# A gated cross-attention model on one core: norms of samples 0 and 1 made inside the narrow attentions, a reordered lead-in, and first expert weights loaded one stage earlier

**Trace summary.** The page is one execution under the profiler, slowest core; times in us unless marked ns, Lnnn a source line. Parts: engine busy times, 40 slices in busy tenths (PEclk is TensorE's granted clock), DMA queues, the critical chain, the costliest instruction groups (busy, mean ns, idle before and its releaser), DMA issues. The chain is left out here.

```text
span 1400.4 us, 19205 instructions
## 1 busy us (share of the span) xinstructions
PE 1159.3 (83%) x6788; PEld 743.3 (53%) x6788; DVE 896.7 (64%) x2279; ACT 671.8 (48%) x1057; POOL 339.5 (24%) x311
## 2 busy tenths in 40 slices
PE   5897999975989888898896798887589979796894
PEld 3343788862444444444443365554466767574434
DVE  6744988986778657766743555444367654857646
ACT  3665545541566555564573366666132311433661
POOL 4212200000235324333434223444110000104112
PEclk9996999996799998998998678889779976796995
DMA  6212000007435334333400475330100000002011
GB/s 162 87 24 94 3 1 1 1 1 189 105 113 136 91 93 105 90 91 93 103 1 1 141 203 155 93 103 1 51 0 1 1 15 1 14 1 59 23 24 31
DMA packets 53038, 87.59 MB, mean 63 GB/s; under 512 B 10071, under 2 KB 16351, under 8 KB 52559
## 3 DMA queue, kind: packets, MB, share of 16 engines
q1 hardware_dynamic: 52287, 85.92, 22.8%
q10 hardware_dynamic: 656, 0.44, 0.1%
HBM read 51.59 MB, written 27.49 MB: 56 GB/s over the span
## 5 line engine op out<-in xcount | busy, mean ns | idle before, releaser
L1998 DVE TENSOR_REDUCE s_score_max<-banks 128x1 f32<-128x512 f32 x256 | 166.6, 685 | 88.4 <-PE banks L1657 88.1
L1853 ACT ACTIVATE s_weights<-banks 128x512 f32<-128x512 f32 x256 | 141.1, 595 | 130.1 <-PE banks L1675 129.5
L1657 PE MATMUL banks<-s_k_stack,s_q_stack 96*128 96x512 f32 x256 | 116.9, 467 | 39.9 <-DVE s_score_max L1998 21.6
L1954 POOL TENSOR_TENSOR s_masked<-s_weights,consts 128x512 f32<-128x512 f32 x64 | 82.1, 1283 | 234.6 <-ACT s_weights L1853 234.4
L1675 PE MATMUL banks<-s_q_stack,s_k_stack 104*128 104x512 f32 x256 | 117.4, 465 | 9.6 <-ACT s_q_stack L1844 4.4
L399 POOL TENSOR_TENSOR rstd<-var_eps,consts 128x4 f32<-128x4 f32 x28 | 29.6, 1057 | 314.4 <-DVE var_eps L391 308.7
L1675 PEld LDWEIGHTS banks<-s_q_stack,s_k_stack 104*128 104x128 f32 x256 | 50.6, 199 | 83.8 <-ACT s_weights L1853 55.6
L1657 PEld LDWEIGHTS banks<-s_k_stack,s_q_stack 96*128 96x128 f32 x256 | 53.6, 210 | 69.4 <-DVE s_score_max L1998 40.5
L1518 POOL TENSOR_TENSOR rstd<-var_eps,consts 128x4 f32<-128x4 f32 x24 | 24.3, 1013 | 270.2 <-DVE var_eps L1510 154.9
L1292 ACT ACTIVATE e_gate_silu<-e_gate_clipped 128x512 f32<-128x512 f32 x64 | 40.4, 631 | 68.8 <-DVE e_gate_clipped L1361 68.8
L1213 PEld LDWEIGHTS banks<-e_w,e_hidden 128*128 128x128 f32 x512 | 66.8, 194 | 8.3 <-issue 1.8
(11 more groups left out here) (420 smaller groups left out, 2993.6 us busy)
## 6 DMA issues: line engine op xcount, KB each, us to landing
s_q_stack<-qk_scratch SPq DMA_DIRECT2D x48, 256.0 KB, 4.0
s_k_stack<-qk_scratch SPq DMA_DIRECT2D x48, 256.0 KB, 6.3
w_q_stack<-qk_scratch SPq DMA_DIRECT2D x48, 256.0 KB, 4.3
qk_scratch<-w_q_parts SPq DMA_DIRECT2D x32, 256.0 KB, 2.4
qk_scratch<-normT_hi SPq DMA_DIRECT2D x26, 256.0 KB, 2.0
qk_scratch<-normT_lo SPq DMA_DIRECT2D x26, 256.0 KB, 2.3
L0x_q_stack<-L0x_q_parts SPq DMA_DIRECT2D x48, 64.0 KB, 2.0
qk_scratch<-s_weights SPq DMA_DIRECT2D x12, 256.0 KB, 3.6
```

The costliest lines, as they stand in the source:

```text
L1657: pe.matmul(bank, qs[0:STK, n % 3, lane, t * P:t * P + P], ks[0:STK, n % 3, lane, :], start=True, stop=True)\
L1853: a.activation(weights(i)[:, lane, :], bank, ACT.Exp, scale=scale).then_inc(b.A.free, 1)
L1954: g.tensor_tensor(pm[:, i % 2, :, :], weights(i)[:, :, kt * P:(kt + 1) * P], core.K("mask").unsqueeze(1).to_broadcast([P, 4, P]), ALU.mult ...
L1998: v.tensor_reduce(mx[:, n % 2, t, lane:lane + 1], bank, AX, ALU.max).then_inc(b.D.free, 1)
```

**Timings so far.**

| what | before |
| --- | --- |
| time, median of 3 runs | 1405.45 us |
| profiled execution, its own time | 1402.14 us |
| its span in the trace | 1400.4 us |
| TensorE matmul busy | 1159.3 us, 83% |
| VectorE busy | 896.7 us, 64% |
| ScalarE busy | 671.8 us, 48% |
| GpSimd busy | 339.5 us, 24% |

**Computes.**

```python
for l in range(4):
    x = x + tanh(g_xattn[l]) * xattn_l(layernorm(x), ctx)
    x = x + tanh(g_ffn[l]) * ffn_l(layernorm(x))
# xattn_0, xattn_3: 16 heads of 8 over 77 keys, out = softmax(q k^T / sqrt(8)) v @ Wo + bo   ("narrow")
# ffn_0:  8 experts of 256, top 2 of x @ gate_w; clipped gate: g * sigmoid(1.702 g) * (v + 1)
# xattn_1: causal self-attention, cross-attention and GELU parts;  ffn_1: 16 experts, top 4, and a shared one
# xattn_2: one head of 128;  ffn_2: three products with +-1 weights
# ffn_3:  real(ifft(fft(x) @ w)) + bias, here one product with a 128x128 matrix M
```

**Change tried.**

- `block_narrow` (layers 0 and 3) makes a second lead, `following`, for samples 0 and 1 of the next stage: statistics at steps 7 and 11, applied at 9 and 13, turned and split at 10 and 14. `block_experts0` and `block_last` build their lead with `ahead=2`, by which all its calls for samples 0 and 1 do nothing.
- The 12 transfers of the keys are split: head groups 0 to 2 on SyncE's queue (9), group 3 on ScalarE's (3).
- In layer 0's lead-in the key parts are made before the small weights are split; the constant of -0.5 is written by GpSimd and no longer loaded.
- The first two chunks of `w1` are loaded at the end of layer 0's attention into a buffer of the core. The experts begin with the gate logits, ahead of the hidden products; the low part of chunk 0 is made by VectorE, and the two sigmoids stand ahead of the first SiLU.

```diff
@@ -153,6 +153,8 @@
         self.wa = [self.sb(self.mem_a)("w_attn_" + k, [P, B_AT - A_AT], F32R) for k in ("lo", "hi")]
+        self.mem_e = ctx.enter_context(ExitStack())
+        self.e_raw = self.sb(self.mem_e)("w_first_raw", [P, 2, 4 * F0])
         self.half(0)
@@ -726,6 +728,7 @@
         lead = Lead(b, "lead", core.x, [b.R] * PAIR)
+        following = Lead(b, "next", core.x, [b.R] * PAIR)
         att = Attend(b, "att", "narrow", t, (D // H) ** -0.5)
@@ -773,6 +778,14 @@
         s_ones = b.sem("ones")
+
+        def keys(eng, ms):
+            b.R.done(eng, "k")
+            eng.wait_ge(s_ones, 1)
+            for m in ms:
+                for g, part in enumerate((0, 1, 0)):
+                    eng.dma_start(f32(t.kc[32 * g:32 * g + 32, :, m, :]), t.kp[32 * m:32 * m + 32, part, :, :])\
+                        .then_inc(s_kd, 16)
 
@@ -841,6 +854,8 @@
                     out(u - 1)
+                if i in (10, 14):
+                    following.tensor(pe, (i - 10) // 4)
                 if i == 8 and load:
@@ -874,13 +889,15 @@
                     a.dma_start(core.R(name), io["row"][:, at:at + D]).then_inc(s_row0, 16)
-                a.wait_ge(s_small, 16)
-                a.activation(core.wsmall[1][:, small], raw_small, ACT.Copy).then_inc(s_small_hi, 1)
                 a.wait_ge(s_col, 16)
-                a.activation(core.tg[:, :], core.col[:, COL["gx"][0]:COL["gx"][0] + 8], ACT.Tanh).then_inc(s_th, 1)
             bank = b.R.read(a, "k")
...
                          bias=core.Cc(L + "bk")).then_inc(s_khi, 1)
+            if load:
+                a.wait_ge(s_small, 16)
+                a.activation(core.wsmall[1][:, small], raw_small, ACT.Copy).then_inc(s_small_hi, 1)
+                a.activation(core.tg[:, :], core.col[:, COL["gx"][0]:COL["gx"][0] + 8], ACT.Tanh).then_inc(s_th, 1)
+            keys(a, (3,))
             lead.scalar_hi(a, 0)
@@ -915,6 +932,8 @@
                     query(u + 2)
+                if i in (10, 14):
+                    following.scalar_hi(a, (i - 10) // 4)
 
@@ -959,22 +978,24 @@
                 v.wait_ge(s_col, 16)
-                v.wait_ge(s_small_hi, 1)
-                v.tensor_tensor(core.wsmall[0][:, small], raw_small, f32(core.wsmall[1][:, small]),
-                                ALU.subtract).then_inc(s_small_lo, 1)
-                v.wait_ge(s_cst, 16)
-                v.tensor_copy(core.identb[:, :], core.K("ident")).then_inc(s_identb, 1)
-                v.wait_ge(s_th, 1)
-                v.wait_ge(s_row0, 32)
-                v.tensor_scalar(core.R("L0bo"), core.R("L0bo"), core.tg[:, 0:1], None, ALU.mult).then_inc(s_bo, 1)
             bank = b.R.read(v, "k")
...
             lead.vector_apply(v, 0)
+            if load:
+                v.wait_ge(s_small_hi, 1)
+                v.tensor_tensor(core.wsmall[0][:, small], raw_small, f32(core.wsmall[1][:, small]),
+                                ALU.subtract).then_inc(s_small_lo, 1)
             stats(1)
             lead.vector_lo(v, 0)
+            if load:
+                v.wait_ge(s_cst, 16)
+                v.tensor_copy(core.identb[:, :], core.K("ident")).then_inc(s_identb, 1)
+                v.wait_ge(s_th, 1)
+                v.wait_ge(s_row0, 32)
+                v.tensor_scalar(core.R("L0bo"), core.R("L0bo"), core.tg[:, 0:1], None, ALU.mult).then_inc(s_bo, 1)
             bank = b.D.read(v, "v")
@@ -1030,8 +1051,15 @@
                     query(u + 2)
+                if i in (10, 14):
+                    following.vector_lo(v, (i - 10) // 4)
                 if m == 2 and u:
                     out(u - 1)
+                if i in (7, 11):
+                    b.D.done(v, ("o", (i - 7) // 4))
+                    following.vector_stats(v, (i - 7) // 4)
+                if i in (9, 13):
+                    following.vector_apply(v, (i - 9) // 4)
                 if i == 7 and load:
@@ -1047,6 +1075,9 @@
             g.memset(f32(t.kc[:, :, :, :]), 1.0).then_inc(s_ones, 1)
+            if load:
+                g.memset(core.K("half"), -0.5).then_inc(s_half, 1)
+                g.wait_ge(s_half, 1)
 
@@ -1058,7 +1089,6 @@
                 g.memset(core.ones2[:, :], 1.0)
-                g.wait_ge(s_cst, 16)
             lead.gpsimd(g, 0)
@@ -1081,13 +1111,15 @@
                 att.newton(g, 4 * u + 3)
+                if u < 2:
+                    following.gpsimd(g, u)
 
...
                 sp.dma_start(core.ctxp[:, :, :], io["ctxT"]).then_inc(s_ctx, 16)
-                sp.dma_start(core.cst[:, :], io["cst"][:, 0:N_CST_KEPT]).then_inc(s_cst, 16)
+                sp.dma_start(core.cst[:, 0:CST["half"][0]], io["cst"][:, 0:CST["half"][0]]).then_inc(s_cst, 16)
                 for u in range(1, PAIR):
@@ -1103,12 +1135,7 @@
 
-            b.R.done(sp, "k")
-            sp.wait_ge(s_ones, 1)
-            for g, part in enumerate((0, 1, 0)):
-                for m in range(4):
-                    sp.dma_start(f32(t.kc[32 * g:32 * g + 32, :, m, :]), t.kp[32 * m:32 * m + 32, part, :, :])\
-                        .then_inc(s_kd, 16)
+            keys(sp, range(3))
             for u in range(PAIR):
@@ -1120,6 +1147,11 @@
                     more(u)
+            if load:
+                size = 4 * F0
+                for c in range(2):
+                    sp.dma_start(core.e_raw[:, c, :], core.io["w1"][:, size * c:size * c + size]).then_inc(s_first, 16)
+                sp.wait_ge(s_first, 32)
 
@@ -1128,7 +1160,7 @@
         sb = core.sb(mem, b.name + "_")
-        raw = sb("w1_raw", [P, 2, 4 * F0])
+        raw = core.e_raw
         wl = sb("w1_lo", [P, 2 * E0 * F0], F32R)
@@ -1145,9 +1177,10 @@
         part = sb("combine_part", [P, HALF * NT, E0])
-        lead = Lead(b, "lead", core.x, [b.D, b.D, b.S, b.S])
+        lead = Lead(b, "lead", core.x, [b.D, b.D, b.S, b.S], ahead=2)
         s_ld = [b.sem(f"load{i}") for i in range(3)]
         s_wh = b.sem("w_hi")
+        s_wl0 = b.sem("w_lo_first")
         s_wl = b.sem("w_lo")
@@ -1197,7 +1230,10 @@
                 if u == 0 and s == 0:
-                    pe.wait_ge(s_wl, e // 2 + 1)
+                    if e < 2:
+                        pe.wait_ge(s_wl0, 1)
+                    else:
+                        pe.wait_ge(s_wl, e // 2)
                 for what, ring in ((0, b.D), (1, b.A)):
@@ -1229,12 +1265,9 @@
             self_bank = [None]
-            lead.tensor(pe, 0)
-            lead.tensor(pe, 1)
-            lead.ready(pe, 0)
+            logits(0)
             hidden(0)
             hidden(1)
-            logits(0)
             hidden(2)
@@ -1263,7 +1296,8 @@
             def w_hi(c):
-                a.wait_ge(s_ld[c % 2], 16 * (c // 2 + 1))
+                if c >= 2:
+                    a.wait_ge(s_ld[c % 2], 16)
                 a.activation(wh[:, chunk(c)], raw[:, c % 2, :], ACT.Copy).then_inc(s_wh, 1)
@@ -1279,11 +1313,10 @@
             w_hi(0)
-            lead.scalar_hi(a, 0)
             w_hi(1)
-            lead.scalar_hi(a, 1)
             a.wait_ge(s_ld[2], 32)
             a.activation(w2[:, :, :], w2[:, :, :], ACT.Copy, scale=1.0 / 1.702).then_inc(s_w2, 1)
+            weights01(0)
             a.wait_ge(s_bv, 1)
@@ -1294,8 +1327,6 @@
                     w_hi(2 + j // 2)
-                if j == 1:
-                    weights01(0)
                 if j == 40:
@@ -1324,9 +1355,6 @@
 
-            lead.gpsimd(g, 0)
-            lead.gpsimd(g, 1)
-            w_lo(0)
             w_lo(1)
@@ -1400,18 +1428,14 @@
 
-            lead.vector_stats(v, 0)
-            lead.vector_stats(v, 1)
-            lead.vector_apply(v, 0)
-            lead.vector_apply(v, 1)
             v.tensor_scalar(bv[:, :, :], core.col[:, b1:b1 + 4 * E0].rearrange("p (e w s) -> p e w s", e=E0, w=2)[:, :, 1, :],
                             1.0, None, ALU.add).then_inc(s_bv, 1)
-            lead.vector_lo(v, 0)
-            lead.vector_lo(v, 1)
+            v.wait_ge(s_wh, 1)
+            v.tensor_tensor(wl[:, chunk(0)], raw[:, 0, :], f32(wh[:, chunk(0)]), ALU.subtract).then_inc(s_wl0, 1)
+            logits(0)
+            choose(0)
             clip(0)
             clip(1)
-            logits(0)
-            choose(0)
             for j in range(n_units + 3):
@@ -1442,14 +1466,14 @@
         def _(sp):
+            sp.dma_start(w2[:, :, :], core.io["w2"]).then_inc(s_ld[2], 16)
+            sp.dma_start(b2[:, :], core.io["b2"]).then_inc(s_ld[2], 16)
             for c in range(E0 // 2):
                 if c >= 2:
-                    sp.wait_ge(s_wl, c - 1)
-                sp.dma_start(raw[:, c % 2, :], core.io["w1"][:, chunk(c)]).then_inc(s_ld[c % 2], 16)
-                if c == 1:
-                    sp.dma_start(w2[:, :, :], core.io["w2"]).then_inc(s_ld[2], 16)
-                    sp.dma_start(b2[:, :], core.io["b2"]).then_inc(s_ld[2], 16)
+                    sp.wait_ge(s_wl0 if c == 2 else s_wl, 1)
+                    sp.dma_start(raw[:, c % 2, :], core.io["w1"][:, chunk(c)]).then_inc(s_ld[c % 2], 16)
```

(5 more changed lines are left out.)

**Outcome.** The kernel needs nearly the same time, 0.4% less.

The changed kernel takes 1395.28 us (median of 20 runs, 1388.34 to 1404.57) against 1402.12 us before (median of 20 runs, 1394.13 to 1407.96). The ratio is 0.996 with a 95% interval of 0.9943 to 0.9977: 5.6 us faster (3.2 to 8.0), less than half of the 13.5 us forecast. The medians lie 6.8 us apart; the ratio weighs all runs, and their means lie 5.8 us apart. The profiled execution took 1392.77 us, its span is 1391.0 us.

What follows compares the result with a forecast made beforehand. Chains of waits, not a busy engine, were taken to bind the kernel where the change acts. Lead-in -3, experts -6.5, last stage -6 and cost +2 sum to -13.5 us: 1405.45 becomes 1392, between 1384 and 1399.

Steps and rivals of the forecast that it cites:

- The likeliest outcome given: Whole kernel: faster by over 0.5%, chance 0.88; within 0.5% had 0.10 and slower 0.02.
- The rival by which VectorE's added work stands ahead of the score maxima: Both attentions: 3.3 us extra VectorE work per sample, all 13 us exposed; gains shrink to 10 us, time 1408; no separate chance.
- The prediction's 6.5 and 6 us for these two places: Layer 0's experts: 6.5 us kept once TensorE is full; last stage: 6 us gained by normalizing sample 3 near 1381.5 us.
- logits first and one table load less: Layer 0's experts: logits start near 126 us, hidden products near 131; without one ScalarE load, third SiLU moves from 146.5 to 140.
- 1 us for each, for eight transposes and disturbed steps: Cost in the two attentions: eight transposes per attention and disturbed steps, 1 us each, 2 in all.
- VectorE some 40 us free over the steps: Within the 16 steps TensorE is busy 88.37 of 96 us and VectorE has some 40 us free.
- The lead-in gave 1.1 us and not 3: Layer 0's lead-in: earlier keys free the queue near 13.5 us, queries are ready near 14.7; this gains 3 us.
- The keys were to start 2.5 us earlier: Layer 0's lead-in: key transfers start some 2.5 us earlier, in nine issues of 0.65 us.
- The queries' own chain was to be ready near 14.7 us: Layer 0's lead-in: the queries' own chain is ready near 14.7 us, after the queue is free near 13.5.
- That layer 3's lead-in gains nothing: Layer 3's lead-in: queue and queries were ready together before, so nothing is gained.

**Why the prediction was right in its direction and had more than twice the gain.**

The change made the kernel 5.6 us faster (ratio 0.996, 0.9943 to 0.9977). The forecast was 13.5 us, from 1405.45 to 1392 us; the measured median of 1395.28 us lies within the range of 1384 to 1399. That is partly luck: the kernel before has a median of 1402.12 us in the longer series, and the measured ratio taken from 1405.45 us would give 1399.8 us, outside the range. The likeliest outcome given, faster by over 0.5% with a chance of 0.88, isn't what was measured: it was 0.4%, with an interval of 0.2 to 0.6%. The rival by which VectorE's added work stands ahead of the score maxima and all of it is exposed, 13 us (1408 us), didn't come true, though its mechanism did in part: the low part stood ahead of an addition that TensorE waits for, and the two attentions paid 6.6 us together.

**The main cause of the gain** is that the norms of samples 0 and 1 are ready when the next stage starts. The last stage fell from 26.7 to 20.1 us, and with the norms left out of the attentions it took 26.7 us again. In the experts' stage the ninth SiLU came 29.0 us in and not 34.7; with the weights loaded late it came at 30.8 us, with the old order of work at 28.8, and with the early weights but without the norms at 34.2. The prediction's 6.5 and 6 us for these two places measured 5.7 and 6.6: both sizes came close. The reason it gave for the first was partly off: it counted on logits first and one table load less, but with the old order put back the third SiLU came 1.1 us later and the ninth no later.

**Where the rest went: the price inside the attentions.** The prediction put down 1 us for each, for eight transposes and disturbed steps, with VectorE some 40 us free over the steps. This is the step that missed by most. Layer 3's attention grew from 108.0 to 111.7 us; without the norms in it, it took 108.5. In layer 0 it was 124.2 us with them and 120.2 without. Of these 4.0 us, 1.1 are the clock: one interval between two negations of maxima took 7.36 us at a granted clock of 0.77, and 6.23 at 1.00 both without the norms and with them. The other 2.9 us are the price: two intervals at the full clock grew by 1.4 and 1.8 us (6.99 for 5.60, 7.18 for 5.43), one shrank by 0.5, and 0.3 us more passed behind the steps. Together 6.6 us, not 2.

A free engine isn't a free place in its queue. VectorE did the new low part, which waits 2.31 us for ScalarE, ahead of the addition to x, and the addition frees one of two banks for scores: TensorE stood still until then. With the addition first, and nothing else changed, layer 3's attention took 110.3 us. That is 1.4 of its 3.7 us; in layer 0 the interval across the same place fell by 1.2 us too. Of the rest in layer 3, 0.5 us are left in this interval (5.94 us for 5.42 before), where TensorE also makes the four transposes of sample 0, and 0.4 us are the four of sample 1, behind the last output product within the steps: from its start to the next score matmul it is 1.35 us for 0.92. Some 0.9 us are the last output product, whose eight matmuls took 2.1 us up to the addition at a clock of 0.50 (1.2 GHz), and 1.2 us before at 1.00. It took 2.0 to 2.1 us in all four kernels with the norms made ahead and 1.2 to 1.4 in the three without. The barrier took 0.4 us more, but it varied from 1.0 to 1.7 us over the runs. Together these are 3.6 of the 3.7 us.

**The lead-in gave 1.1 us and not 3.** Three steps failed. The keys were to start 2.5 us earlier and started 1.2 us earlier (8.87 for 10.05): the activation that makes them became ScalarE's first, so the table load of 1.28 us moved from 3.59 us, where ScalarE was idle, to 6.35 us, behind the wait for the keys' product and into the chain. The Trainium skill, "ScalarE: Activation LUTs", section "What ACT_TABLE_LOAD costs", gives about 1283 ns for the load, and the trace agrees. The same section adds a drain, for 2.66 us per switch of tables; in the experts' stage the SiLU started 1.29 us after its load did, and the load 0.02 us after the last sigmoid ended (133.44 and 133.46), so here a switch cost 1.3 us. The queries' own chain was to be ready near 14.7 us; VectorE wrote their last part up to 15.97 us (17.00 before), and their transfers started at 16.00, with the queue free since 14.79. And the first scores had been held nearly as much by VectorE's spread of the keys as by the queries' transfers: before it ended at 22.03 us, 0.4 us ahead of the first scores, so a freer queue alone could bring no more than 0.4 us. The rest of the gain is that the spread itself began 1.0 us earlier (18.55 for 19.58), right behind the low part of sample 1 in VectorE's order both times. That layer 3's lead-in gains nothing was right.

**The sum with the measured terms**: -1.1 (lead-in) - 5.7 (experts) - 6.6 (last stage) + 6.6 (both attentions) = -6.8 us, inside the measured 3.2 to 8.0. The profiled execution showed -9.4 us, with a luckier clock in the two first stages and 2.5 us more in the unchanged ones.

**What to carry to other kernels.**

Work that a stage can do for its successor is worth the successor's lead-in almost in full (6.6 us of a lead-in of 6.9 in the last stage, 5.7 of 7.9 in the experts). Its price is set by what it stands in front of: put a new instruction that waits for another engine behind the one that frees a bank, and look whether the first activation in a lead-in pulls a table load into the chain. Before two chains are shortened, see which ends last and by how much: early weights without norms made ahead brought 0.1 us in the experts' stage, and late weights with them lost 1.8 us.

**What the runs showed of the hardware.**

The same code takes other times from one kernel to the next through TensorE's clock. The wide cross-attention is the same in all these kernels; in the windows view of the kernel before and of the one with the old order it reads, in this order:

```profile
781.50:1007.50 226.00, 185.46 (x1040) 121.69 (x1040) 106.06 (x264) 130.18 (x182) 78.87 (x78) 0.79 0.40 108
```

```profile
772.10:1009.00 236.90, 199.88 (x1040) 132.16 (x1040) 105.65 (x264) 130.65 (x182) 78.75 (x78) 0.74 0.39 103
```

At a mean clock of 0.74 for 0.79 it took 10.9 us more, nearly twice the effect of the whole change; the other engines' busy times agree within 0.5 us. The stretch from the ninth to the 29th SiLU in the experts shows the same on a small scale. Before, after, and with the addition first:

```profile
160.53:219.99 59.46, 55.39 (x341) 47.21 (x340) 53.42 (x163) 30.41 (x51) 2.12 (x2) 0.97 0.00 1
```

```profile
153.18:211.08 57.90, 53.81 (x341) 45.91 (x340) 53.44 (x163) 30.44 (x51) 2.13 (x2) 1.00 0.00 1
```

```profile
152.49:213.06 60.57, 56.80 (x341) 48.85 (x340) 53.52 (x163) 30.40 (x51) 2.13 (x2) 0.94 0.00 1
```

It took 57.9, 59.5 and 60.6 us at clocks of 1.00, 0.97 and 0.94. The Trainium skill, "TensorE: Matmul & The Clock Gate", section "Part 1: The HAM clock gate (the "warmup" mystery)", calls the transition run-variable, and these traces agree: the same stage ran at 0.79 and at 0.74. So a change of some microseconds in a kernel of 1400 is read from its own stage, beside that stage's clock, and not from one span.

VectorE is slowed while GpSimd works beside it: in the kernel with early weights and no norms made ahead, four normalizations of 128x128 took 0.34 us each ahead of GpSimd's split of the weights and four took 0.75 to 0.77 us beside it; in the kernel before, all eight ran ahead of the split at 0.34 us. GpSimd wasn't seen to pay: its split took 5.55 us beside them and 5.62 us in the kernel before. The Trainium skill, "GPSIMD Engine Reference", section "8. Key points", says that GpSimd shares its SBUF interfaces with VectorE, with contention in some forms of VectorE's instructions; the trace agrees: beside GpSimd this one took 0.76 us for 0.34.
